# A transformer tower's steady iteration laid out in pairs of steps

## What was changed

The tables work with slots, four to each pair of steps: one in the even step, and three in the odd step (ahead of the values, behind them, and at the step's end). The values products of two chunks are issued together in the odd step. Turns, MLP stages, max pieces and gathers are put on new slots. The two layer norms of the steady iterations use bn_stats and bn_aggr, four tiles at a time, in place of a sum, a square and a second sum; GpSimd centres and takes the power in halves. The combination of MLP weights moves from iteration 1 to iteration 0.

```diff
-MT_AT = (12.5, 16, NS + 2, NS + 9.5)
-T_STEADY = ([(3 * c + 4, 0, "xT", c) for c in range(BLOCKS)] + [(3 * c + 5, 0, "proj", c) for c in range(BLOCKS)]
-            + [(3 * c + 7, 1, "qkT", c) for c in range(BLOCKS)]
-            + [(int(s), int(s % 1 > 0), "mT", c) for c, s in enumerate(MT_AT)])
+def slot(h):
+
+    return h // 4 * 2 + (h % 4 > 0), max(h % 4 - 1, 0)
+
+
+TURNS_AT = {"xT": (6, 10, 17, 25), "proj": (8, 14, 22, 30), "qkT": (12, 18, 26, 34), "mT": (32, 38, 2 * NS + 4, 2 * NS + 20)}
+T_STEADY = [(*slot(h), k, c) for k, at in TURNS_AT.items() for c, h in enumerate(at)]
...
+GATHER_AT = {1: 2, 2: 1, 8: 1, 9: 3, 10: 1, 11: 1, 12: 1, 13: 3, 14: 1, 15: 2}
...
-MAX_AT = {11: 3, 12: 1,
-          13: 2, 14: 3, 15: 3,
-          16: 2, 17: 3, 18: 2, 19: 3, NS: 1, NS + 1: 1,
-          NS + 2: 2, NS + 3: 1, NS + 4: 2, NS + 5: 2, NS + 6: 2, NS + 7: 3, NS + 8: 3, NS + 9: 1}
+MAX_AT = {s: 3 if s % 2 else 1 for s in range(10, NS + 10)}
+MAX_OPEN = {8: 4, 9: 4, 10: 4, **{s: 4 if s % 2 else 2 for s in range(NS, NS + 8)}, NS + 8: 2, NS + 9: 2}
...
+MLP_AT = (12, 13, 16, 17, 19, 20, 21, 23, 24, 25, 27, 28, 29, 31, 32, 33, 35, 36, 37, 39)
 F_EVENTS = sorted(
-    [(h // 2, h % 2, "attn", i) for i, h in enumerate((8, 16, 2, 4))]
-    + [(min(h + 2 * j, 2 * NS - 1) // 2, min(h + 2 * j, 2 * NS - 1) % 2, k, c) for c, h in enumerate((19, 22, 29, 32))
-       for j, k in enumerate(("x2T", "in", "mlp0", "mlp1", "out")) if (j, c) != (0, 0)]
-    + [(10, 0, "x2T", 0)])
+    [(*slot(h), "attn", i) for i, h in enumerate((9, 15, 1, 4))]
+    + [(*slot(h), k, c) for h, (c, k) in zip(MLP_AT, ((c, k) for c in range(BLOCKS)
+                                                     for k in ("x2T", "in", "mlp0", "mlp1", "out")))])
...
+        def early(todo):
+
+            return min(2, (len(todo) + 1) // 2) if len(todo) > 1 else 0
...
@@ scalar
-                if s == 4 and before and not is_last(b):
-                    act.wait_ge(ln_xc[1], b)
-                    act.wait_ge(ln_x[0], b if prepares else BATCH - 2)
-                    nc.scalar.activation(xn[0][:, :, :], xn[1][:, :, :], ACT.Square).then_inc(ln_sq[1], 1)
...
@@ tensor
-                half = (len(todo) + 1) // 2
-                for point in range(2):
-                    if point == 1:
-                        lb, lpar, ls = lagging(b, par, s, LAG)
-                        if exists(lb):
-                            values(lb, lpar, ls)
-                    now = todo[half:] if point else todo[:half]
+                half = early(todo)
+                for point in range(3):
+                    if point == 1 and s % 2:
+                        for lag in (LAG + 1, LAG):
+                            lb, lpar, ls = lagging(b, par, s, lag)
+                            if exists(lb):
+                                values(lb, lpar, ls)
+                    now = (todo[:half], [], todo[half:])[point]
...
@@ vector
-            def sums(n, which, src):
-
-                v, st = nc.vector, stat[n]
-                v.tensor_reduce(st[:, 2 * which, :], src, AX.X, ALU.add)
-                v.drain()
-                if which == 0:
-                    v.tensor_scalar(st[:, 1, :], st[:, 0, :], 1.0 / D, None, ALU.mult).then_inc(ln_sum[n], 1)
-                else:
-                    v.tensor_scalar(st[:, 4, :], st[:, 2, :], 1.0 / D, EPS, ALU.mult, ALU.add).then_inc(ln_var[n], 1)
+            def spread(n, src, c):
+
+                v, tiles = nc.vector, range(TPB * c, TPB * c + TPB)
+                v.drain()
+                for t in tiles:
+                    v.bn_stats(moments[:, t, :], src[:, t, :])
+                v.drain()
+                for t in tiles:
+                    v.bn_aggr(mv[n][:, t, :], moments[:, t, :])
+                if c % 2:
+                    half = slice(TPB * (c - 1), TPB * (c + 1))
+                    v.drain()
+                    v.tensor_scalar(stat[n][:, 4, half], mv[n][:, half, 1], EPS, None, ALU.add).then_inc(ln_var[n], 1)
+
+            def norms(b, par, s):
+
+                attends, before, _, _ = on(b)
+                for nb, c in spread_at(b, s):
+                    if c == 0:
+                        dve.wait_ge(*rows_in(nb))
+                        if due(nb - 2):
+                            dve.wait_ge(ln_x[0], nb - 2)
+                    spread(0, G[nb % 2], c)
+                if s in (1, 2) and before and not is_last(b):
+                    spread(1, H1[1 - par], s + 1)
+                if s == 5 and before and not is_last(b):
+                    dve.wait_ge(ln_h, b)
+                    low_part()
+                if s in (10, 12) and attends and not is_it(b, 7):
+                    if s == 10 and due(b):
+                        dve.wait_ge(ln_x[1], b)
+                    spread(1, H1[par], s // 2 - 5)
```

More of the change, by code:

```diff
@@ L78 @@
 NM = len(PIECES)
-MT_AT = (12.5, 16, NS + 2, NS + 9.5)
-T_STEADY = ([(3 * c + 4, 0, "xT", c) for c in range(BLOCKS)] + [(3 * c + 5, 0, "proj", c) for c in range(BLOCKS)]
-            + [(3 * c + 7, 1, "qkT", c) for c in range(BLOCKS)]
-            + [(int(s), int(s % 1 > 0), "mT", c) for c, s in enumerate(MT_AT)])
+def slot(h):
+    return h // 4 * 2 + (h % 4 > 0), max(h % 4 - 1, 0)
+TURNS_AT = {"xT": (6, 10, 17, 25), "proj": (8, 14, 22, 30), "qkT": (12, 18, 26, 34), "mT": (32, 38, 2 * NS + 4, 2 * NS + 20)}
+T_STEADY = [(*slot(h), k, c) for k, at in TURNS_AT.items() for c, h in enumerate(at)]
 T_OPEN = [(0, 0, "xT", 0), (1, 0, "proj", 0), (2, 0, "qkT", 0), (3, 0, "xT", 1), (4, 0, "proj", 1), (5, 0, "qkT", 1),
           (6, 0, "xT", 2), (7, 0, "proj", 2), (8, 0, "qkT", 2), (9, 0, "mT", 0), (9, 1, "xT", 3), (10, 1, "proj", 3),
-          (11, 0, "mT", 1), (NS, 0, "qkT", 3), (NS + 4, 1, "mT", 2), (NS + 9, 1, "mT", 3)]
+          (11, 0, "mT", 1), (NS, 0, "qkT", 3), (NS + 5, 0, "mT", 2), (NS + 10, 0, "mT", 3)]
+GATHER_AT = {1: 2, 2: 1, 8: 1, 9: 3, 10: 1, 11: 1, 12: 1, 13: 3, 14: 1, 15: 2}
 NORM_AT, ROWS_AT = (1, 4, 6, 8), (3, 5, 8, 10)
@@ L100 @@
 OPENING = sum(1 for e in T_ALL if e[0] == -1)
-MAX_AT = {11: 3, 12: 1,
-          13: 2, 14: 3, 15: 3,
-          16: 2, 17: 3, 18: 2, 19: 3, NS: 1, NS + 1: 1,
-          NS + 2: 2, NS + 3: 1, NS + 4: 2, NS + 5: 2, NS + 6: 2, NS + 7: 3, NS + 8: 3, NS + 9: 1}
-MAX_OPEN = {8: 4, 9: 4, 10: 4, NS: 3, NS + 1: 3, NS + 2: 3, NS + 3: 3,
-            NS + 4: 2, NS + 5: 3, NS + 6: 3, NS + 7: 3, NS + 8: 3, NS + 9: 2}
+MAX_AT = {s: 3 if s % 2 else 1 for s in range(10, NS + 10)}
+MAX_OPEN = {8: 4, 9: 4, 10: 4, **{s: 4 if s % 2 else 2 for s in range(NS, NS + 8)}, NS + 8: 2, NS + 9: 2}
 assert all(sum(table.values()) == NM for table in (MAX_AT, MAX_OPEN))
@@ L115, in max_table @@
     return MAX_OPEN if nb == 0 else MAX_AT
+MLP_AT = (12, 13, 16, 17, 19, 20, 21, 23, 24, 25, 27, 28, 29, 31, 32, 33, 35, 36, 37, 39)
 F_EVENTS = sorted(
-    [(h // 2, h % 2, "attn", i) for i, h in enumerate((8, 16, 2, 4))]
-    + [(min(h + 2 * j, 2 * NS - 1) // 2, min(h + 2 * j, 2 * NS - 1) % 2, k, c) for c, h in enumerate((19, 22, 29, 32))
-       for j, k in enumerate(("x2T", "in", "mlp0", "mlp1", "out")) if (j, c) != (0, 0)]
-    + [(10, 0, "x2T", 0)])
+    [(*slot(h), "attn", i) for i, h in enumerate((9, 15, 1, 4))]
+    + [(*slot(h), k, c) for h, (c, k) in zip(MLP_AT, ((c, k) for c in range(BLOCKS)
+                                                     for k in ("x2T", "in", "mlp0", "mlp1", "out")))])
 NF = len(F_EVENTS)
 USES = ("x2T", "in", "mlp0", "mlp1", "out")
-F_SEVENTH = sorted(F_EVENTS + [(15, 0, "own", 2)])
-F_LAST = [(1, 1, "x2T", 0), (1, 1, "x2T", 1), (2, 0, "attn", 3), (2, 0, "in", 0), (2, 0, "in", 1), (2, 1, "mlp0", 0),
+F_SEVENTH = sorted(F_EVENTS + [(15, 1, "own", 2)])
+F_LAST = [(1, 2, "x2T", 0), (1, 2, "x2T", 1), (2, 0, "attn", 3), (2, 0, "in", 0), (2, 0, "in", 1), (2, 1, "mlp0", 0),
           (2, 1, "mlp0", 1), (3, 0, "x2T", 2), (3, 0, "mlp1", 0), (3, 1, "in", 2), (3, 1, "mlp1", 1), (4, 0, "x2T", 3),
@@ L178, in tower_kernel @@
         mean_var = sb("mean_var", [P, TILES, 2])
+        mv = [sb(f"mv{n}", [P, TILES, 2]) for n in range(2)]
         X = [sb(f"X{n}", [P, TILES, D]) for n in range(2)]
@@ L232, in tower_kernel @@
         hres_in = sem("hres_in")
-        ln_sum = [sem(f"ln_sum{n}") for n in range(2)]
-        ln_xc = [sem(f"ln_xc{n}") for n in range(2)]
         ln_var = [sem(f"ln_var{n}") for n in range(2)]
-        ln_sq = [sem(f"ln_sq{n}") for n in range(2)]
         ln_rstd = [sem(f"ln_rstd{n}") for n in range(2)]
@@ L331, in pieces @@
                 [(n, b, True) for n in piece_at(b, NS + s)] if attends else [])
+        def early(todo):
+            return min(2, (len(todo) + 1) // 2) if len(todo) > 1 else 0
         def borrowed(b, s):
             todo = pieces(b, s)
-            return todo[:(len(todo) + 1) // 2] if len(todo) > 1 else []
+            return todo[:early(todo)]
         first_banks = [S[1][:, 0:QB], S[1][:, QB:2 * QB], M[:, :], S[0][:, 0:QB], S[0][:, QB:2 * QB]]
@@ L359, in lagging, with in_queue, spread_at @@
```

(73 more changed lines are left out.)

## What the kernel has to compute

```python
def reference(x, table, attn_weights, ffn_weights):      # x: (8, 2048) ids
    h = table[:, 192:256][x]                             # (8, 2048, 64) f32
    h = h + attn(layernorm(h), ...)
    h = h + ffn(layernorm(h), ...)
    return h

def attn(x):
    c_q, c_kv = x @ Wq_comp, x @ Wkv_comp
    q = concatenate([c_q @ Wqc, rope(c_q @ Wqr)])        # 48 + 16 columns
    k = concatenate([c_kv @ Wkc, rope(c_kv @ Wkr)])
    v = c_kv @ Wv
    return softmax(causal(q @ k.T / 8)) @ v

def ffn(x):                                              # an expert for each 256 tokens
    h = relu(x @ Wi.T + bi)                              # 64 -> 128
    for l in range(2):
        h = relu(h @ Ws[l] + bs[l] + h @ Wr[l, e].T + br[l, e] + h)
    return h @ Wo.T + bo
```

## The kernel as it stood

| what | value |
|---|---|
| median of 3 runs | 652.0 us |
| profiled execution, its own time | 652.11 us |
| its span in the profile | 650.3 us |
| TensorE busy (92% of the span) | 596.7 us |
| VectorE busy | 365.5 us |
| ScalarE busy | 332.7 us |
| GpSimd busy | 317.6 us |
| TensorE in the chain of work that ended last | 82% |
| values products, line 727, x640 | 159.2 us |

### Its profile

One profiled execution on the slowest core, in us unless ns is written; L12 is line 12 of the kernel. 1 busy time (PEld: TensorE's weight loads), 2 busy tenths in 40 slices (PEclk: granted clock), 3 DMA queues, 4 the chain that ended last, 5 costly groups with the idle time before them and its releaser, 6 DMA issues.

```text
span 650.3 us, 9289 instructions
## 1 busy us (share of the span) xinstructions
PE 596.7 (92%) x2926; PEld 377.7 (58%) x2926; DVE 365.5 (56%) x866; ACT 332.7 (51%) x537; POOL 317.6 (49%) x369
## 2 busy tenths in 40 slices
PE   0477889989999999999999999999999999999998
PEld 0354544556666566655666566655666566655566
DVE  5576746884457635674357625674357625477222
ACT  5222334445664565455664465445664565445555
POOL 5775453586526843576526853576614520143011
PEclk9997999999999999999999999999999999999999
DMA  6553455105531345106530345206530235200211
GB/s 86 69 120 98 126 117 117 29 6 141 135 65 16 69 105 147 34 10 140 131 70 14 72 97 145 43 9 136 129 76 10 57 83 141 45 17 17 82 34 49
DMA packets 52721, 50.16 MB, mean 77 GB/s; under 512 B 26114, under 2 KB 37186, under 8 KB 52674
## 3 DMA queue, kind: packets, MB, share of 16 engines
q1 hardware_dynamic: 48578, 45.37, 27.0%
q0 software_dynamic: 4096, 4.20, 7.5%
HBM read 7.47 MB, written 4.19 MB: 18 GB/s over the span
## 4 chain that ended last, share of the span: by engine, by line
PE 82%; DVE 8%; issue 4%; DVEq 2%; ACT 2%; POOL 2%; DMA 0%; ACTq 0%; POOLq 0%
PE Y L727 19%; PE S L708 10%; PE S L709 9%; PE F L824 8%; PE M L782 8%; PE S L782 5%; PE T L753 5%; PE F L829 4%; PE F L802 4%; PE T L758 2%; PE F L810 2%; DVE pm L1024 2%; POOL G L492 1%; DVEq L940 1%; DVE M L1021 1%
## 5 line engine op out<-in xcount | busy, mean ns | idle before, releaser
L626 ACT ACTIVATE prob<-S 128x1024 f32<-128x1024 f32 (+2 forms) x160 | 143.3, 896 | 155.4 <-PE S L709 152.8
L727 PE MATMUL Y<-prob,X 128*64 128x512 f32 (+3 forms) x640 | 159.2, 555 | 0.0
L492 POOL DMA_INDIRECT G<-in_table,rows_all x128 | 126.8, 991 | 32.8 <-issue 24.9
L708 PE MATMUL S<-Q,K 128*128 128x512 f32 (+1 forms) x320 | 129.1, 408 | 11.5 <-DVE pm L1024 4.5
L709 PE MATMUL S<-Q,K 128*128 128x512 f32 (+1 forms) x320 | 116.2, 367 | 0.0
L1024 DVE TENSOR_REDUCE pm<-S 128x1 f32<-128x512 f32 x104 | 70.3, 686 | 42.0 <-PE S L782 41.7
L1024 DVE TENSOR_REDUCE pm<-M 128x1 f32<-128x512 f32 x88 | 60.7, 690 | 57.4 <-PE M L782 57.0
L708 PEld LDWEIGHTS S<-Q,K 128*128 128x128 f32 x320 | 60.6, 189 | 34.6 <-issue 20.4
L782 PEld LDWEIGHTS M<-K,Q 128*128 128x128 f32 x145 | 27.4, 189 | 85.9 <-DVE pm L1024 38.4
L782 PE MATMUL M<-K,Q 128*128 128x512 f32 (+2 forms) x145 | 68.3, 471 | 0.8 <-DVE pm L1024 0.8
L613 ACT ACTIVATE hid<-F,wexp 128x256 f32<-128x256 f32 x112 | 46.9, 470 | 39.7 <-PE F L824 39.5
(11 more groups left out here) (144 smaller groups left out, 832.1 us busy)
## 6 DMA issues: line engine op xcount, KB each, us to landing
K<-QKh SPq DMA_DIRECT2D x64, 128.0 KB, 2.4
Q<-QKh SPq DMA_DIRECT2D x64, 128.0 KB, 2.4
wexp<-experts SPq DMA_DIRECT2D x60, 129.0 KB, 2.1
K<-QKl SPq DMA_DIRECT2D x32, 128.0 KB, 2.4
Q<-QKl SPq DMA_DIRECT2D x32, 128.0 KB, 2.5
H<-G SPq DMA_DIRECT2D x8, 512.0 KB, 3.3
out<-O SPq DMA_DIRECT2D x32, 128.0 KB, 1.9
G<-in_table,rows_all POOLq DMA_INDIRECT x128, 3.7
```

Source lines behind the costliest of these rows:

```text
L492: nc.gpsimd.indirect_dma_start(out=G[nb % 2][:, t, :], out_offset=None, in_=table_rows, in_offset=bass.IndirectOffsetOnAxis(ap=rows_all[:, ...
L626: nc.scalar.activation(prob[s % PBUF][:, first:end], S[s % 2][:, first:end], ACT.Exp).then_inc(p_ready, 1)
L708: nc.tensor.matmul(dst, K1[par][:, ks], Q1[par][:, qs], start=True, stop=False)
L727: ins = nc.tensor.matmul(Y[D * half:D * half + D, q0:q0 + w], X[par][:, part[0], :], prob[s % PBUF][:, col:col + w], start=first and not ( ...
```

## On the chip

Change in run time: +1.8%.

The changed kernel takes 663.19 us (median of 4 runs, 662.58 to 665.66) against 652.18 us before (median of 4): ratio 1.0175, with a 95% interval of 1.0148 to 1.0202. It is 11.0 us slower. The profiled execution spans 661.8 us, 11.5 us more than before.

The account below looks back on a forecast made before the run. The prediction took TensorE to bound the kernel, busy 71.91 of 73 us. From 652 us it took 16 us for paired values and gave back 4 us: 640 us, 8 times in 10 between 628 and 652.

Parts of the forecast that it names:

- What bounds the kernel: Where the change acts, TensorE sets the pace, busy 71.91 of 73 us; time falls only by work it no longer does.
- What a pair saves: Values products on TensorE: 80 visits of 160 go, each costing 0.20 us beyond its columns, 16 us less.
- what is given back: VectorE now and then holding a bank, and turns and MLP in even steps with less TensorE cover: 4 us back.
- None for opening and end: Kernel's opening and end: no time given back there.
- The rival: Some 56 quarters hold max pieces and TensorE 0.4 us each, 22 us; even steps expose MLP round trips: 660 us; slower 0.14.

## Afterwards

### Why the prediction was wrong

The prediction was 640 us, in a range of 628 to 652 us, with a chance of 0.82 for faster. The kernel takes 663.2 us, 11.0 us slower than before. The main cause is that TensorE now waits for VectorE's maxima: in the first steps of each steady iteration this eats nearly all that the pairs save (in iteration 3 TensorE is busy for 3.7 us less and idle for 3.2 us more), and in iteration 0 these waits grew by 10.3 us.

- **What bounds the kernel.** It said that TensorE sets the pace, from 71.91 us busy in 73. This was right for the kernel before, and the time should have followed TensorE's work. It did not, because the change made TensorE wait: its busy time fell by 19.0 us and its idle time rose by 30.5 us.
- **What a pair saves.** It priced a visit to the 64-wide values at 0.20 us beyond its columns, 16 us for 80 visits. The mechanism is right and the size too small: with the values made single again in the changed kernel, the same 190 matmuls in the second half of an iteration took 38.6 us instead of 37.0 us, 0.32 us for each of five visits, which would be 26 us for 80 (an estimate from this one stretch). The Trainium skill, page "TensorEngine Tiling (Array Packing)", section "Key Properties", states that a change of tiling mode drains TensorE. By that rule two changes in place of four is what the pair saves, and the measured 0.32 us agrees; no run separates such a drain from the visit's other costs.
- **The step that failed: what is given back.** It gave back 4 us in all, for banks that VectorE holds and for even steps without values, as VectorE's 32 us of idle time could take the norm quarters (bn_stats and bn_aggr over four tiles). VectorE was indeed hardly busier (41.26 us in 73, before 40.93 us). But an average has no place in it. In steps 1 to 3 of each iteration VectorE has two quarters of 1 us, two normalisations of attention and six reductions of pieces, in a fixed order, and the scores of step 4 wait for the last of them. In iteration 3 this hold costs 3.1 us: with the two quarters left out and three gathers moved off that place, the iteration took 70.1 us instead of 73.2 us (before: 73.7 us). Iterations 1 to 6 together took 421.5 us instead of 442.7 us (before: 442.8 us). So 21 us were given back there, not 4 us (3.2 us of them are half-speed clock in iterations 4 and 5). The whole kernel so altered took 640.14 us, 12 us less than before and 23 us less than the changed kernel; it leaves out work that the result needs, so it places the cause and is no better kernel.
- **What it did not see: the collision.** Part of the hold is no work of VectorE's at all. The two gathers of step 1 push GpSimd's 1.9 us multiply over an addition of VectorE's, which then takes 1.56 us instead of 0.43 us in iterations 1, 3, 4 and 5. With only the three gathers moved, the kernel took 655.25 us instead of 663.19 us. Of the 3.0 us that the two held in steps 2 and 3 of iteration 3, the collision was 1.1 us and the quarters 1.9 us. The addition is slow in the kernel before too, once in each of iterations 1 to 6 (1.77 us at 347.56 us in its trace), but there TensorE's waits on VectorE stay small, 2.4 us on the masked reduction in six iterations.
- **"None for opening and end": a term put at nothing.** Iterations 0 and 1 became 8.1 us longer together, the end 1.5 us. This is most of the net loss of 11.5 us in the spans. In iteration 0 TensorE waited 14.5 us for reduced pieces where it had waited 4.2 us. Some 4 us of the iteration's 9.8 us are half-speed clock, shown by two kernels that run the same instructions there: steps 5 to 9 took 29.4 us at a granted clock of 0.83, and 24.6 us at 1.00. The other 5.7 us (78.7 us against 73.0 us) had 10.2 us at half speed against 6.8 us, so between 4 and 5.7 us aren't clock. Which of the pairs, the new slots or the moved weight sums brings them stays open: with single values and the old split of max pieces the iteration still took 77.9 us, but with 13.7 us at half speed. The moved weight sums fit the 1.7 us that iteration 1 gained; that wasn't separated.
- **The rival.** It named quarters that hold the pieces, 0.4 us each, and bare even steps that expose ScalarE's round trips on the MLP, for about 660 us. The time is near, the reasons only in part: the two quarters at the head held 1.9 us of an iteration, the collision and the clock were not in it, and between 139 and 577 us TensorE had no wait of note on the MLP. With the pairs alone on the old slots such waits did come, 5.6 us in four iterations.

The two parts of the change need each other. The pairs alone, on the old slots, took 688.26 us; the new slots with single values took 686.24 us. Pairs leave even steps bare, and of the schedules tried only the one made for them covers the round trips.

### What to carry to other kernels

When an engine that isn't the bottleneck gets its work in other portions, price it where the bottleneck next waits for it, step by step, and not against its idle time over an iteration. Where two holds follow each other on one engine, taking one away can show little, as it moves the other (here two norm quarters worth 1.9 us showed 1.1 us, as an addition then lay longer under a multiply), so test them together (3.0 us) before you call either harmless. And look at what a third engine's work is pushed onto: three gathers moved by a few steps were worth 8 us.

### What the runs showed of the hardware

- One VectorE addition of 128x256 f32 with both inputs in SBUF took 0.43 us by itself, 1.56 us over part of a GpSimd multiply of 1.87 us, and 2.43 us over all of it (this last with the two norm quarters left out). The Trainium skill, page "SBUF — State Buffer", section "Summary: rules for kernel authors", states that of such two the one that issues second is blocked until the first has finished. In the 2.43 us case the addition's recorded start (425.65) is ahead of the multiply's (425.91), the multiply kept its length (1.88 us), and the addition still ended after it (428.08 against 427.79). So the recorded starts don't show the order of that rule; the recorded GpSimd spans are rough.
- TensorE's clock fell to half (1.2 GHz) for stretches of 3.4 us. The three in iteration 0's steps 5 to 9 began 0.3 to 1.5 us after waits of 2.33, 2.07 and 3.23 us had ended. The waits alone don't settle it: with the same waits, 2.34, 2.05 and 3.23 us, the kernel without the two quarters had no such stretch in these steps, and the changed kernel's 2.30 us wait brought one in iterations 4 and 5 and none in iteration 3. Those two iterations took 74.8 us and iteration 3 73.2 us, so a stretch on busy steps cost about 1.6 us. Iteration 2 also had one and took 73.2 us; it lay over the head, ahead of the scores' wait, which was 0.4 us there instead of 2.3 us. A gap of TensorE can thus be paid for twice, and shortening one can give back more than its own length: with the gathers moved, iterations 4 and 5 each lost 1.1 us of this wait and 2.7 us of their length.
